# The second local stage starts inside the latent stage's last round: norm in 12 and 4 tiles, first batch turned, projected and scored there, in buffers of its own

**Profiler page.** The page is one execution under the profiler, slowest core; times in us unless marked ns, Lnnn a source line. Parts: engine busy times, 40 slices in busy tenths (PEclk is TensorE's granted clock), DMA queues, the critical chain, the costliest instruction groups (busy, mean ns, idle before and its releaser), DMA issues.

```text
span 847.1 us, 21912 instructions
## 1 busy us (share of the span) xinstructions
PE 748.9 (88%) x8578; PEld 521.1 (62%) x8578; DVE 583.2 (69%) x1639; ACT 400.0 (47%) x996; POOL 194.7 (23%) x392
## 2 busy tenths in 40 slices
PE   1669999995679999998999789999869999998997
PEld 1535555553556777777877355555446777777885
DVE  5947887875854777775766767778464777786664
ACT  2525445442524454443454266667624445443443
POOL 6103453332110010000356155441110001000000
PEclk9969999996989999999999799999979999999999
DMA  6000000000000000000005213332000000000000
GB/s 232 0 1 1 1 2 2 1 1 1 1 2 2 3 2 3 2 2 2 2 17 154 57 40 96 92 96 61 2 1 2 4 2 3 2 2 2 13 15 26
DMA packets 13764, 20.06 MB, mean 24 GB/s; under 512 B 1504, under 2 KB 12128, under 8 KB 12256
## 3 DMA queue, kind: packets, MB, share of 16 engines
q1 hardware_dynamic: 13520, 18.48, 7.5%
q10 hardware_dynamic: 144, 0.20, 0.1%
HBM read 14.35 MB, written 4.19 MB: 22 GB/s over the span
## 4 chain that ended last, share of the span: by engine, by line
PE 76%; DVE 11%; issue 5%; ACT 5%; POOL 1%; DMA 1%; DVEq 0%; ACTq 0%; POOLq 0%; SPq 0%
PE bank L1747 8%; PE bank L1819 7%; PE bank L1805 5%; PE bank L1789 4%; PE bank L1754 3%; PE bank L1845 3%; PE bank L1140 3%; PE bank L1182 3%; PE bank L615 3%; PE bank L1167 2%; PE bank L2009 2%; PE bank L1948 2%; PE bank L1961 2%; PE bank L627 2%; PE bank L1956 2%
## 5 line engine op out<-in xcount | busy, mean ns | idle before, releaser
L1526 DVE TENSOR_REDUCE arena<-bank 128x2 f32<-128x512 f32 x128 | 84.9, 687 | 31.9 <-PE bank L1140 30.7
L2396 DVE TENSOR_REDUCE arena<-bank 128x4 f32<-128x768 f32 x64 | 61.4, 959 | 62.0 <-PE bank L1789 54.1
L1306 ACT ACTIVATE arena<-bank 128x512 f32<-128x512 f32 x128 | 74.5, 593 | 40.4 <-PE bank L1167 40.1
L1747 PE MATMUL bank<-arena,w_sb 128*128 128x256 f32 x256 | 75.3, 419 | 1.3 <-ACT arena L2106 1.3
L2284 POOL TENSOR_TENSOR arena<-arena,c_sb 128x8 bf16<-128x8 f32 x32 | 9.0, 283 | 264.8 <-issue 230.7
L2127 ACT ACTIVATE arena<-bank 128x768 f32<-128x768 f32 x64 | 51.9, 811 | 25.4 <-PE bank L1811 25.4
L1747 PEld LDWEIGHTS bank<-arena,w_sb 128*128 128x128 f32 x256 | 45.6, 197 | 20.5 <-issue 14.0
L1805 PE MATMUL bank<-arena 64*64 64x192 f32 (+1 forms) x1024 | 54.9, 309 | 0.0
L1140 PE MATMUL bank<-arena 72*128 72x256 bf16 x256 | 51.2, 283 | 3.1 <-DVE arena L1526 2.9
L1805 PEld LDWEIGHTS bank<-arena 64*64 64x64 f32 x1024 | 35.1, 132 | 25.6 <-issue 22.2
L1167 PE MATMUL bank<-arena 128*128 128x256 bf16 x256 | 49.3, 276 | 0.1
(11 more groups left out here) (312 smaller groups left out, 1738.7 us busy)
## 6 DMA issues: line engine op xcount, KB each, us to landing
arena<-q_dram SPq DMA_DIRECT2D x24, 192.0 KB
arena<-k_dram SPq DMA_DIRECT2D x24, 192.0 KB
w_sb<-w_dram SPq DMA_DIRECT2D x2, 1538.5 KB, 10.1
q_dram<-arena SPq DMA_DIRECT2D x24, 64.0 KB, 2.8
k_dram<-arena SPq DMA_DIRECT2D x24, 64.0 KB, 2.1
x<-x_dram SPq DMA_DIRECT2D x4, 256.0 KB, 4.7
out_dram<-x SPq DMA_DIRECT2D x4, 256.0 KB, 2.3
arena<-arena SPq DMA_DIRECT2D x32, 4.0 KB
```

The lines of the kernel that those rows point to most:

```text
L1306: act.activation(a_pT[:, u % (2 * GROUP), :, :].rearrange("p k t -> p (k t)"), bank[2 + u % 2][:, :], ACT.Exp).then_inc(S["p"], 1)
L1526: dve.tensor_reduce(a_mx[:, i % 2, :, u % GROUP], bank[s % 2][:, :].rearrange("p (h k) -> p h k", h=HALVES), AX_X, ALU.max, negate=True).t ...
L1747: ins = pe.matmul(to[:, j * T:(j + 1) * T], w_sb[:, at:at + P], g_zT[b % 2][:], start=True, stop=True)
L2396: dve.tensor_reduce(g_mx[:, s, :, :, i].rearrange("p h j -> p j h"), two_banks(0)[:, :, 0:SPAN].rearrange("p j (h k) -> p j h k", h=HALVES ...
```

**Old kernel.**

| what | before |
| --- | --- |
| runs (us) | 850.07, 852.69, 852.70; median 852.69 |
| profiled execution (us) | 848.87, of which the span from first to last instruction is 847.1 |
| PE busy | 748.9 us, 88% of the span |
| DVE, ACT, POOL busy | 583.2 (69%), 400.0 (47%), 194.7 (23%) |
| mean granted clock of PE | 0.965 of full speed |
| latent stage's last projection, first turned scores of R2 | end at 614.0, start at 636.1 us of the span |

**Reference program.**

```
x = x + 0.5 * ffn(layernorm(x))             # F1
x = x + linear_attention(layernorm(x))      # L
x = x + 0.5 * ffn(layernorm(x))             # F2
x = x + 0.5 * local(layernorm(x))           # R1
x = x + latent_attention(layernorm(x))      # A
x = x + 0.5 * local(layernorm(x))           # R2, the same weights as R1
```

```
light = softmax(q k' / 8 over the window and its two neighbours) v, of ln(x) Wqkv, times Wout
         # 8 heads of 64, windows of 64 tokens
route:   s = x . routing_token, 50 iterations of a scaled softmax over the 256 tokens,
         the 64 (queries) and 128 (keys) best tokens of each batch
heavy = attention of the chosen tokens, put back at their places; a null vector elsewhere
out   = heavy + light
```

**Patch.** R2's beginning is cut in two. The first part runs inside the latent stage's last rounds (b = 7 and 8), on the same queues:

- VectorE: at u 4 of round 7 it merges the statistics of tiles 0 to 11 and builds their variances; at u 9 it ends their norm, normalises tiles 0 and 1 and scales them. At u 0 of round 8 it copies q01, normalises tiles 2 to 7 and scales tiles 2 and 3; at u 9 it copies q23 and takes the top of pair 0.
- ScalarE: Ln and Exp for 12 tiles at u 8 of round 7, zT of batch 0 at u 13; k01 at u 0 and k23 at u 10 of round 8.
- PE: turns batch 0 at u 12 of round 7 and projects q01 and k01 at u 15; in round 8 q23 at u 6, half of the masking and the scores of pair 0 at u 8, k23 at u 10.
- POOL's fills wait for R1's statistics and not for those of A.

The second part is in `route_*`, under `if S["lead"]`, in place of round -1: the norm of tiles 12 to 15, the scores of pairs 1 to 3, the values, the turning and projections of batch 1, and groups 0 to 2. The loop then begins at b = 0 and is as before. R2's light buffers get a layout of their own (`light2`), so that the first part lies over nothing the latent stage still reads. The first results use banks 6, 0, 1 and 6, and the groups of R2 all use bank 7. R1 does what it did; its light buffers are cut in another order. Helpers move (`light_tensor`, `light_scalar`, `light_vector`) so that both stages can call them. The core of the diff:

```diff
 # latent_tensor
+                    if b == B - 1 and u == 12:
+                        pe.wait_ge(S["mT"], B * NGROUPS)
+                        turn_z(0)
+                    if b == B - 1 and u == 15:
+                        pe.wait_ge(S["mx"], B * AH)
+                        route_qk("q01", 0)
+                        route_qk("k01", 0)
+                    if b == B and u == 6:
+                        route_qk("q23", 0)
+                    if b == B and u == 8:
+                        pe.wait_ge(before["q_sb"], 2 * before["first"] + 1)
+                        pe.wait_ge(before["k_sb"], 2 * before["first"] + 1)
+                        hide_unseen((0, 1))
+                        route_scores(0, 0)
+                    if b == B and u == 10:
+                        route_qk("k23", 0)
 # latent_scalar
+                    if b == B - 1 and u == 8:
+                        inv_sqrt_scalar(act, before["roots_before"] + 1, 3, before["soon"])
+                    if b == B - 1 and u == 13:
+                        route_z(0)
+                    if b == B and u == 0:
+                        route_k("k01", 0)
+                    if b == B and u == 10:
+                        route_k("k23", 0)
 # latent_vector
                         if u == 12:
                             if b == B:
-                                aggregate_early(dve, S)
+                                aggregate(dve, range(before["soon"].stop, TILES - HALVES))
                             add_output(b - 1)
...
+                    if b == B - 1 and u == 4:
+                        begin, _, normalise_first, normalise_group, scale_z, route_q, route_top = before["lead_vector"]
+                        dve.wait_ge(S["st_psum"], (B - 1) * AH)
+                        norm_start(dve, begin, ROUTE_ROOTS, range(before["soon"].stop), before["soon"])
+                        dve.sem_inc(root_in, 1)
+                    if b == B - 1 and u == 9:
+                        norm_end(dve, before, begin, 2, 1, before["soon"])
+                        normalise_first()
+                        scale_z(0)
+                    if b == B and u == 0:
+                        route_q("q01", 0)
+                        normalise_group(0, HALVES)
+                        dve.wait_ge(before["ry"], before["nth"] * GROUPS + 1)
+                        scale_z(1)
+                        normalise_group(1)
+                    if b == B and u == 9:
+                        route_q("q23", 0)
+                        route_top(0, 0)
 # banks
+        FIRST_BANKS = {0: 6, 1: 0, 2: 1, 3: 6}
+        def bank_of(S, at):
+            return FIRST_BANKS.get(at, 4 + at % 2) if S["lead"] else 4 + at % 2
+        def group_bank(S, g):
+            return bank[7 - (g + 1) % S["group_banks"]]
 # route_tensor
-            turn_z(0)
-            project_qk("q01", 0)
-            project_qk("k01", 0)
-            pe.wait_ge(S["zero"], FILLS * (S["nth"] + 1))
-            hide_unseen()
-
-            for b in range(-1, B + 1):
+            if S["lead"]:
+                scores(0, 1)
+                turn_z(1)
+                project_v(0, 0)
+                hide_unseen((2, 3))
+                scores(0, 2)
+                project_qk("q01", 1)
+                turn_tops(0, 0)
+                pe.wait_ge(*prev)
+                turn_group(0)
+                scores(0, 3)
+                project_qk("k01", 1)
+                turn_group(1)
+                project_v(0, 1)
+                turn_group(2)
+            else:
...
+            for b in range(0 if S["lead"] else -1, B + 1):
 # route_scalar
+            if S["lead"]:
+                copy_z(1)
+                copy_v(0, 0)
+                inv_sqrt_scalar(act, S["roots_before"] + 2, 3, S["late"])
+                copy_tops(0, 0)
+                copy_group(0)
+                copy_k("k01", 1)
+                copy_group(1)
+                copy_v(0, 1)
+                copy_group(2)
 # route_gpsimd
-            pool.wait_ge(*prev)
+            pool.wait_ge(*(S["lead"] or prev))
 # route_vector
+            if S["lead"]:
+                dve.wait_ge(*prev)
+                norm_start(dve, begin, ROUTE_ROOTS, range(TILES - HALVES, TILES), S["late"])
+                dve.sem_inc(root_in, 1)
+                top(0, 1)
+                normalise_group(2)
+                norm_end(dve, S, begin, 2, 2, S["late"])
+                top(0, 2)
+                copy_q("q01", 1)
+                normalise_group(3)
+                top(0, 3)
 # stages
+        soon = slice(0, 3 * TILES // 4)
+        late = slice(soon.stop, TILES)
+        R1.update(lead=None, group_banks=2, light_memory=light1)
+        R2.update(lead=(stats, R1["batches_before"] + B), group_banks=1, light_memory=light2, soon=soon, late=late)
```

More of the change, by code:

```diff
@@ L9 @@
+from collections import namedtuple
 from contextlib import ExitStack
@@ L1673, in build @@
         h_out = stage("h_out", [NQ + 1, D])
+        behind = stage_memory(23236)
+        third = stage_memory(ARENA - 3 * 2 * AH * T // 2 + 2 * AH * T // 2)
+        fifth = stage_memory(ARENA - AH * T // 2)
+        light2 = light_memory(behind, third, third, fifth, fifth, stage_memory(LATENT_AT))
         ROUTE_SEMS = ("begin zero ry ryT_psum ryT s_psum s z exp ln iter_order "
@@ L1731, in turn_z @@
             def turn_z(b):
[L1732 removed]
+                to = input_bank(S, "z", b)
                 input_free("z", b)
@@ L1791, in scores, with route_tensor @@
                 ins.then_inc(S["sc_psum"], 1)
+            return turn_group, route_scores, turn_z, project_qk, project_v, turn_tops, hide_unseen, scores, seen
+        def route_tensor(pe, S, prev, ahead_of=None):
+            first = S["first"]
+            (turn_group, route_scores, turn_z, project_qk, project_v, turn_tops, hide_unseen, scores,
+             seen) = light_tensor(pe, S)
             def turned_scores(b, pair):
@@ L2146, in route @@
                     weights()
-            copy_z(0)
-            copy_k("k01", 0)
-            for b in range(-1, B + 1):
+            if S["lead"]:
[8 more added lines that the diff above has]
+                copy_group(2)
+            else:
+                norm_scalar(act, S, 2)
+                copy_z(0)
+                copy_k("k01", 0)
+            for b in range(0 if S["lead"] else -1, B + 1):
                 now, ahead, ahead2, behind = 0 <= b < B, b + 1 < B, b + 2 < B, b >= 1
@@ L2328, in route_gpsimd, with light_vector, normalise_first @@
             every_batch(S, null_values)
-        def route_vector(dve, S, prev, ahead_of=None):
+        ROUTE_ROOTS = [(1e-5, 0.0), (0.0, 1e-24 / D)]
+        def light_vector(dve, S):
             first = S["first"]
-            dve.wait_ge(*prev)
-            begin, began = chain(dve, S["begin"], norm_links(2) + 3, S["nth"])
-            norm_vector(dve, S, begin, [(1e-5, 0.0), (0.0, 1e-24 / D)])
+            begin, began = chain(dve, S["begin"], norm_links(2) + 3, S["nth"], 0,
+                                 norm_links(2) * (2 if S["lead"] else 1) + 3)
+            def normalise_first():
+                for t in range(HALVES):
+                    ins = normalise(dve, y_all[:, t:t + 1, :], 0, t)
+                begin(ins)
             def normalise_group(g, start=0):
@@ L2340, in normalise_group, with scale_z, copy_q, top @@
                 ins.then_inc(S["ry"], 1)
+            def scale_z(b):
+                if b > 0:
+                    dve.wait_ge(S["in_psum"], input_done(S, "z", b - 1))
+                for h in range(HALVES):
+                    t = b * HALVES + h
+                    ins = dve.tensor_scalar(S["light_memory"].z[:, h:h + 1, :], y_all[:, t:t + 1, :], scale2[:, t:t + 1], None, ALU.mult)
+                ins.then_inc(S["gz"], 1)
+            def copy_q(kind, b):
+                n = 2 * (kind == "q23")
+                dve.wait_ge(S["in_psum"], input_done(S, kind, b))
+                dve.tensor_scalar(S["light_memory"].q[b % 2][:, n:n + 2, :], input_bank(S, kind, b)[:, :].rearrange("p (a t) -> p a t", a=2),
+                                  SCALE_G, None, ALU.mult).then_inc(S["q_sb"], 1)
+            def top(b, pair):
+                s, i = divmod(pair, 2)
+                dve.wait_ge(S["sc_psum"], 4 * (first + b) + pair + 1)
+                if i == 0:
+                    wait(dve, S["m_split"], 2 * (2 * (first + b - 1) + s) + 2)
+                dve.tensor_reduce(S["light_memory"].mx[:, s, :, :, i].rearrange("p h j -> p j h"),
+                                  two_banks(0)[:, :, 0:SPAN].rearrange("p j (h k) -> p j h k", h=HALVES),
+                                  AX_X, ALU.max, negate=True).then_inc(S["mx"], 1)
+            return begin, began, normalise_first, normalise_group, scale_z, copy_q, top
+        def route_vector(dve, S, prev, ahead_of=None):
+            first = S["first"]
+            if S["lead"]:
+                begin, began, normalise_first, normalise_group, scale_z, copy_q, top = S["lead_vector"]
+            else:
```

(3 more changed lines are left out.)

241 lines of the change are left out of this document (121 added, 120 removed).

**After the run.** Faster: a run takes 1.2% less time than it did.

The changed kernel takes 841.62 us (median of 4 runs, 841.18 to 845.67) against 852.47 for the kernel before in the same runs. The ratio is 0.9876, 95% interval 0.9843 to 0.9908: 7.8 to 13.4 us less. The profiled execution took 841.46 us, its span 839.7.

The account below looks back on a forecast made before the run. PE idles at the boundary between the latent and last local stages, 22.16 us. Less a 9.7 us lead and a 4.2 us later tail, 8.2 us go: median 852.69 to 844.5 us, range 839.5 to 849.5.

Parts of the forecast that it names:

- The lead: From the latent stage's last projection's end to R2's first turned scores: 9.7 us, bounds 7.9 and 11.1.
- waits of 0.7 and 1.1: PE's two waits in the lead for VectorE's tops of pairs 1 and 2.
- The tail: Latent stage's end, up to its last output projection: ends 4.2 us later, bounds 3.7 and 6.5.
- three waits: PE's waits before the latent stage's last three steps, 0.60, 0.68 and 0.47 us: covered by added work, 1.75 us absorbed.
- The added steps: Batch 0's turning, projections, half masking and one score step put into the latent stage's end: 5.44 us of PE.
- ScalarE's roots: Ln and Exp in round 7: 0.55 us, of which some 0.25 delay PE's projection of batch 6.
- the turning's wait: PE at the turning of batch 0 waits 0.2 to 0.3 us for VectorE's scaled tiles.
- The clock: Lower clock under R2's first two projections at the boundary: 3.73 - 2.12 = 1.6 us of the gain.
- The clock did not fall in the lead: Rival: clock falls in the lead, costing 4.2 us; gain 4.0, 848.7 us; chance 0.10.
- The gain is not given back: Rival: router's chain on VectorE sets the stage's end, so nothing is gained, 852.7 us; chance 0.05.
- the loop is not slower on its new addresses: Rival: R2's steady loop runs slower on its own buffers' addresses, 860.9 us; chance 0.05.
- I would be wrong if it grew: Sign: from R2's first turned scores to the span's end stays at 211.0 us; growth would refute the prediction.

Follow-up runs that it names:

- e4: Changed kernel plus one projection (result not read) in the lead, ahead of the second half of the masking; 844.84 us in one run, lead unchanged at 9.66 us.
- e2: Changed kernel with VectorE's order in the lead turned: tops of pairs 1 and 2 and q01's copy before the norm's end; ratio 0.9856, 841.64 us.
- e5: Changed kernel plus one projection (result not read) in the latent stage's last round, behind k23; 844.03 us in one run, tail 15.54 to 16.41 us.
- e1: Kernel before plus unread matmuls filling PE's idle time: three in the latent stage's last steps, five in the wait for R2's norm; ratio 0.9962, 850.75 us.
- e3: Changed kernel with batch 0's early turning, projections and scores moved back to the lead's head, early norm kept; ratio 0.9913, 845.82 us.

**Why the prediction was right.**

*Size and sign.* Forecast 844.5 us, measured 841.62; a gain of 8.2 against 9.82 in the stretch and 7.8 to 13.4 in the times. The profiled execution was forecast at 840.7 and took 841.46, which is closer than the argument deserves: of the 9.82 us, 602.39 - 601.05 = 1.34 were lost ahead of the boundary and 212.11 - 211.03 = 1.08 behind the first turned scores, where the clock fell in the last round (0.62 in 832:836). The times named for the changed profile were met by luck, too: the last projection ends at 617.93 (618.2 forecast) because the tail began 1.34 later and was 1.6 shorter than forecast.

*The lead* was forecast at 9.7 us and is 9.66, with waits of 0.7 and 1.1 against 0.88 and 0.62. The first is longer because PE's scores start 0.15 us behind the end of the top (619.81 + 0.96 = 620.77; 620.92), for which I had nothing. The second is shorter because VectorE's instructions start before the row's end of the one ahead (620.69), because the second norm's end took 622.92 - 621.71 = 1.21 us for four tiles and not 1.39, and because PE came to it later: its own steps fill 9.66 - 1.50 = 8.16 us, not 7.9. So the sum is closer than its parts. The reason for the waits (tops behind the norm on one queue) is shown by e4 and e2.

*The tail* is the mis-sized term: 4.2 us forecast, bounds 3.7 to 6.5, measured 15.54 - 12.93 = 2.61, below both. The mechanism held (three waits gone, PE pacing, e5). Four sizes were off. The added steps cost 5.14 and not 5.44 when packed (1.93 for q01 and k01, 0.86 for k23). ScalarE's roots delayed the projection of batch 6 by (607.44 - 602.39) - (606.03 - 601.05) = 0.07 and not 0.25; the turning's wait was 0.27. The last projection took 0.61 and not 0.81. And I counted as absorbed only the three waits the timeline names, where the chain of the kernel before also ran over ScalarE in front of the last value steps:

```profile
607.87 0.26 ACT arena L1306
...
608.23 1.22 ACT arena L1306 x2
609.45 0.04 issue
609.50 1.12 PE bank L1182 x16
```

Those exponentials were waited for before; q01 and k01 now stand in that time, as I had written without putting a number to it. By the rows: from the start of batch 6's projection to the first of the last three steps it is 611.17 - 606.03 = 5.14 us before and 614.99 - 607.44 = 7.55 after, 2.41 more, although 0.41 + 1.93 + 1.06 = 3.40 of work and a wait of 0.27 came in. So 1.26 were absorbed there, where the timeline names 0.60. Of the 1.6 us by which the tail was overestimated, this and the closer packing of the last turnings make about 0.9.

*The clock.* I gave it 1.6 us; e1 measures 2.16, since turning batch 0 and the last projection also ran slow. What I had not seen is that the early projections themselves keep it up: without them it falls again (e3), which costs 30.49 - 27.51 = 2.98.

*Rivals.* The clock did not fall in the lead: with five transposing steps in 9.66 us, two of them in 622:624, this trace shows 1.00 in 620:622 and 622:624. The Trainium skill (TensorE: Matmul & The Clock Gate, Part 4: PE-mode transpose) says that the full clock did not engage for transposes in one kernel. This trace does not agree for transposes mixed with other products.

The gain is not given back, and the loop is not slower on its new addresses: from the first turned scores to PE's last turning it is 840.61 - 636.07 = 204.54 us before and 831.92 - 627.59 = 204.33 after, and 204.32 to 204.34 in the six other profiles with this loop. From the first turned scores to the end it is 212.1 us against 211.0; I had written that I would be wrong if it grew. It did, by the clock of the last round (before, then after):

```profile
840.61 0.44 PE L2000 MATMUL bank<-c_sb,arena 128*128 128x128 f32 x2 [0.99 <-DVE arena L2627]
841.53 1.09 PE L2009 MATMUL bank<-w_sb,arena 128*64 128x128 f32 x8 [0.47 <-ACT arena L2226]
```

```profile
831.92 0.44 PE L2096 MATMUL bank<-c_sb,arena 128*128 128x128 f32 x2 [0.99 <-DVE arena L2767]
832.83 1.86 PE L2105 MATMUL bank<-w_sb,arena 128*64 128x128 f32 x8 [0.47 <-ACT arena L2339]
```

In the profiles of the experiments that distance lies between 210.96 and 212.56. The longest is that of e1, whose last rounds are those of the kernel before: it grows without the change, too.

**What to carry to other kernels.**

At a stage boundary, count three things apart: the serial chain that leaves the path (here 5.35 us), the clock that the idle time costs afterwards (2.16), and the work that fits into the waits of the stage before (2.31). For the last, read the waits from the chain as well as from the timeline, or the room is underestimated. Compare two profiles by a stretch that holds the edit, not by the span: in two executions of the changed kernel the stretch repeated to 0.01 us where the spans differed by 1.7 (839.7 and 841.4).

**What was not expected.**

Without the early projections the clock fell in the changed kernel, too (e3: 0.50 in 616:618), which no sum had: 2.98 us. Matmuls whose results nobody reads made the kernel before faster (0.9962, 0.9938 to 0.9986), with the granted clock at 1.00 through the boundary; the prediction had not thought of it, e1's expectation had. The time of an unchanged 600 us of code differs by 6.3 us between one execution of the kernel before and one of e1, which share it (601.05 and 607.38).
